# GNN layer with residual and layer norm: source rows fetched one by one for fourteen columns, shared between the sync queue and ScalarE's queue

## What was changed

Every third group from 6 to 45 (fourteen groups instead of seven) has its fourth source column fetched row by row, in three steps instead of six. In each of these steps the sync engine starts 32 row DMAs and ScalarE's queue 11 or 10. ScalarE loads its numbers in two small loads a step, each behind the first activation of a run of normalising activations, and starts one row DMA behind each of the activations that follow. The loads of node rows and of `same` move from the sync engine to ScalarE's queue, late in the step. The row numbers are kept as byte offsets (made once by VectorE), and the row DMAs address x and the output as bytes.

```diff
--- before.py
+++ after.py
...
@@ -28,8 +29,9 @@
 FIRST = 2
-BY_ROW_STEPS = (24, 20, 24, 20, 20, 20)
-BY_ROW_LAST = 42
+BY_ROW_STEPS = (32, 32, 32)
+BY_ACT_STEPS = (11, 11, 10)
+BY_ROW_FIRST, BY_ROW_LAST = 6, 45
@@ -56,10 +58,13 @@
     CHECKED = GROUPS - 2
     SPLIT = 10
     REST_ROWS = E - P * (COLS - 1)
-    assert 0 < REST_ROWS <= 2 * BY_ROW_STEPS[1] and sum(BY_ROW_STEPS) == P
-    BY_ROW = [g for g in range(len(BY_ROW_STEPS), BY_ROW_LAST + 1, len(BY_ROW_STEPS))]
-    assert BY_ROW[-1] <= BY_ROW_LAST and BY_ROW_LAST + 4 < GROUPS - 1
+    assert 0 < REST_ROWS <= 2 * BY_ROW_STEPS[1] and sum(BY_ROW_STEPS) + sum(BY_ACT_STEPS) == P
+    BY_ROW = [g for g in range(BY_ROW_FIRST, BY_ROW_LAST + 1, len(BY_ROW_STEPS))]
+    assert BY_ROW_FIRST >= len(BY_ROW_STEPS) and BY_ROW_LAST + 4 <= GROUPS
     assert E % SPLIT == 0 and N < FAR
+    ROW = 4 * D
+    x_bytes, out_bytes = (rows.rearrange("n f -> (n f)").bitcast(U8) for rows in (x, out))
     src_pad = nc.dram_tensor("src_pad", [E_PAD], I32).ap()
...
@@ -260,11 +268,12 @@
             c, g = COLS - 1, GROUPS - 1
             _, index = nc.values_load_multi_w_load_instructions(
                 out_rows[c % P:c % P + 1, first:first + n], engines=[kind],
-                min_val=0, max_val=N - 1, skip_runtime_bounds_check_because="what lies outside of the output is skipped")
+                min_val=0, max_val=ROW * (N - 1), skip_runtime_bounds_check_because="what lies outside of the output is skipped")
             eng.wait_ge(dve_normed, g + 2)
             eng.wait_ge(z_stored[g % RING], stored(g))
             for p, i in enumerate(index):
-                eng.dma_start(out[bass.ds(i, 1), :], edge_z[first + p:first + p + 1, g % EDGE_RING, QUAD - 1, :],
+                eng.dma_start(out_bytes[bass.ds(i, ROW)].rearrange("(a f) -> a f", a=1),
+                              edge_z[first + p:first + p + 1, g % EDGE_RING, QUAD - 1, :].bitcast(U8),
                               bounds_check="skip_entire_dma").then_inc(done, 16)
         def src_gathered_to(g):
@@ -284,13 +293,6 @@
                 rows = x[first_node(t):first_node(t) + NODES, :].rearrange("(p j) f -> p j f", j=ROWS)
                 sp.dma_start(node_x[:, q], rows).then_inc(x_in[q], 16)
-            def load_same(g):
-                q, n = g % RING, min(2, GROUPS - g)
-                wait(sp, sum_done, g - RING + 2)
-                row = goes_on[EDGES * g:EDGES * (g + n)].rearrange("(a w) -> a w", a=1).partition_broadcast(P)
-                sp.dma_start(same[:, q:q + n, :].rearrange("p g w -> p (g w)"), row).then_inc(same_in[q // 2], 16)
             def normed(t):
                 sp.wait_ge(act_normed, t + 1)
                 sp.wait_ge(dve_normed, t + 1)
@@ -309,13 +311,14 @@
             def load_numbers(c, what, first, n):
                 _, index = nc.values_load_multi_w_load_instructions(
-                    list_rows[c % P:c % P + 1, c // P, what, first:first + n], engines=[mybir.EngineType.SP],
-                    min_val=0, max_val=N - 1, skip_runtime_bounds_check_because="it is the number of a row of x")
+                    list_at[c % P:c % P + 1, c // P, what, first:first + n], engines=[mybir.EngineType.SP],
+                    min_val=0, max_val=ROW * (N - 1), skip_runtime_bounds_check_because="a row of x begins there")
                 return index
             def rows_by_row(to, index, first, done):
                 for p, i in enumerate(index):
-                    sp.dma_start(to[first + p:first + p + 1, :], x[bass.ds(i, 1), :]).then_inc(done, 16)
+                    sp.dma_start(to[first + p:first + p + 1, :].bitcast(U8),
+                                 x_bytes[bass.ds(i, ROW)].rearrange("(a f) -> a f", a=1)).then_inc(done, 16)
             def numbers_of(t):
@@ -387,16 +390,10 @@
             sp.dma_start(whole(goes_on), all_same[:, :]).then_inc(goes_on_out, 16)
             with nc.allow_non_contiguous_dma(reason="one destination a group"):
                 sp.dma_start(last_dst[:, :], dst_pad[1:E_PAD + 1].rearrange("(a g w) -> a g w", a=1, w=EDGES)[:, :, EDGES - 1]).then_inc(last_dst_in, 16)
-            sp.wait_ge(goes_on_out, 16)
-            load_same(0)
             load_x(2)
-            sp.wait_ge(lists_in, 16 * 6)
+            sp.wait_ge(list_at_made, 2)
             rows = numbers_of(0)
             for t in range(STEPS + 2):
-                if has_nodes(t + 3):
-                    load_x(t + 3)
-                if (t + 1) % 2 == 0 and 2 <= t + 1 < GROUPS:
-                    load_same(t + 1)
                 gather_by_row(rows)
                 if has_nodes(t - 2):
                     normed(t - 2)
@@ -423,7 +420,8 @@
                     pe.wait_ge(src_gathered[q], src_gathered_to(t - 1))
                     if t - 1 in BY_ROW:
                         k = BY_ROW.index(t - 1)
-                        pe.wait_ge(src_by_row[k % 2], 16 * P * (k // 2 + 1))
+                        pe.wait_ge(src_by_row[k % 2], 16 * sum(BY_ROW_STEPS) * (k // 2 + 1))
+                        pe.wait_ge(src_by_act[k % 2], 16 * sum(BY_ACT_STEPS) * (k // 2 + 1))
                     if t == GROUPS:
                         pe.wait_ge(rest_by_row, 16 * 2 * REST_ROWS)
                 elif what == "dst":
@@ -584,6 +582,20 @@
                     to = node_xT[:, what % 2, HIGH, :]
                 act.activation(to, turned_ps[:, place % 2, :], ACT.Copy).then_inc(turn_copied, 1)
+            def load_x(t):
+                q = t % RING
+                if t >= RING:
+                    act.wait_ge(z_done, out_place[t - RING, 3] + 1)
+                rows = x[first_node(t):first_node(t) + NODES, :].rearrange("(p j) f -> p j f", j=ROWS)
+                act.dma_start(node_x[:, q], rows).then_inc(x_in[q], 16)
+            def load_same(g):
+                q, n = g % RING, min(2, GROUPS - g)
+                wait(act, sum_done, g - RING + 2)
+                row = goes_on[EDGES * g:EDGES * (g + n)].rearrange("(a w) -> a w", a=1).partition_broadcast(P)
+                act.dma_start(same[:, q:q + n, :].rearrange("p g w -> p (g w)"), row).then_inc(same_in[q // 2], 16)
             def node_relu(t, k):
                 act.wait_ge(pre_done, NQ * t + k + 1)
@@ -604,13 +616,58 @@
                 wait(act, scale_done, t)
                 act.activation(std[:, blocks], stats[:, t % 2, blocks, 2], ACT.Sqrt, bias=eps[:, :], scale=1.0 / P).then_inc(std_done, 1)
-            def normalise(t, blocks, last=False):
+            def load_numbers(t, half):
+                for g in BY_ROW:
+                    part = t - (g - len(BY_ACT_STEPS))
+                    if 0 <= part < len(BY_ACT_STEPS):
+                        if part == 0 and half == 0 and g >= AHEAD:
+                            act.wait_ge(turned, turn_place[g - AHEAD + 1, "src"] + 1)
+                        c, n = QUAD * g + QUAD - 1, (BY_ACT_STEPS[part] + 1 - half) // 2
+                        first = sum(BY_ROW_STEPS) + sum(BY_ACT_STEPS[:part + half]) - n * half
+                        _, index = nc.values_load_multi_w_load_instructions(
+                            list_at[c % P:c % P + 1, c // P, SRC, first:first + n], engines=[mybir.EngineType.Activation],
+                            min_val=0, max_val=ROW * (N - 1), skip_runtime_bounds_check_because="a row of x begins there")
+                        return g, first, index
+                return None
+            def gather_row(rows, p):
+                if rows is not None and p < len(rows[2]):
+                    g, first, index = rows
+                    act.dma_start(src_x[first + p:first + p + 1, g % AHEAD, QUAD - 1, :].bitcast(U8),
+                                  x_bytes[bass.ds(index[p], ROW)].rearrange("(a f) -> a f", a=1)
+                                  ).then_inc(src_by_act[BY_ROW.index(g) % 2], 16)
+            def normalise_one(t, b):
+                z = block_of(t, b)
+                return act.activation(z, z, ACT.Identity, bias=shift[:, t % 2, b:b + 1], scale=scale[:, t % 2, b:b + 1])
+            def normalise(t, run, rows=None, first_row=0):
                 act.wait_ge(shift_done, t + 1)
-                for b in blocks:
-                    z = block_of(t, b)
-                    scaled = act.activation(z, z, ACT.Identity, bias=shift[:, t % 2, b:b + 1], scale=scale[:, t % 2, b:b + 1])
-                if last:
-                    scaled.then_inc(act_normed, 1)
+                for k, b in enumerate(ACT_RUNS[run]):
+                    normalise_one(t, b)
+                    gather_row(rows, first_row + k)
+            def normalise_behind_load(t, run, step_of_rows, half):
+                act.wait_ge(shift_done, t + 1)
+                blocks = ACT_RUNS[run]
+                normalise_one(t, blocks[0])
+                rows = load_numbers(step_of_rows, half)
+                for k, b in enumerate(blocks[1:]):
+                    normalise_one(t, b)
+                    gather_row(rows, k)
+                return rows
```

(46 more changed lines are left out.)

## What the kernel has to compute

```python
h = relu(concat([x[src], x[dst]], -1) @ msg_w1 + msg_b1)       # x: [100000, 128] f32
message = h @ msg_w2 + msg_b2                                  # 25000 edges, sorted by dst
messages = segment_sum(message, dst, num_segments=100000)
u = relu(concat([x, messages], -1) @ upd_w1 + upd_b1)
out = layernorm(x + u @ upd_w2 + upd_b2)                       # over the 128 features
```

## Where the time went without the edit

| | before |
|---|---|
| median of 3 runs | 739.28 us (738.67 to 740.59) |
| profiled execution | 740.22 us, its span 738.6 us |
| mean granted clock of TensorE | 0.986 |
| PE, weight loads of PE, DVE | 697.9, 581.6, 686.0 us busy (94%, 79%, 93%) |
| ACT, POOL | 652.9, 557.0 us busy (88%, 75%) |
| DMA | 148.44 MB, mean 201 GB/s |

### Its profile

How to read it: one execution, slowest core, us unless ns; L and a number is a source line. 1 busy time by engine, 2 the same in 40 slices (tenths; PEclk the granted TensorE clock), 3 DMA queues, 4 the chain that set the end, 5 groups by cost and what they waited for, 6 DMA issues and landing times. The chain is left out here.

```text
span 738.6 us, 17776 instructions
## 1 busy us (share of the span) xinstructions
PE 697.9 (94%) x4521; PEld 581.6 (79%) x4521; DVE 686.0 (93%) x1507; ACT 652.9 (88%) x1429; POOL 557.0 (75%) x589
## 2 busy tenths in 40 slices
PE   1999999999999999999999999999999999999960
PEld 1788888888888888888888888888888888888840
DVE  4799999999999999999999999999999999999961
ACT  1699999999999999999999999999999999999971
POOL 6777777777777777777777777777777777777776
PEclk9999999999999999999999999999999999999995
DMA  5755675665665665675575666576476566563332
GB/s 157 250 171 178 203 260 183 226 231 192 219 230 185 229 225 179 215 244 180 195 251 194 206 228 205 167 253 222 165 241 221 177 233 234 169 239 115 130 137 99
DMA packets 43069, 148.44 MB, mean 201 GB/s; under 512 B 15275, under 2 KB 18030, under 8 KB 30425
## 3 DMA queue, kind: packets, MB, share of 16 engines
q1 hardware_dynamic: 22323, 110.88, 41.2%
q0 software_dynamic: 18496, 36.40, 18.1%
q10 hardware_dynamic: 2148, 0.02, 0.2%
HBM read 84.71 MB, written 64.25 MB: 202 GB/s over the span
## 5 line engine op out<-in xcount | busy, mean ns | idle before, releaser
L611 ACT ACTIVATE node_z<-node_z,shift,scale 128x128 f32<-128x128 f32 x735 | 303.3, 489 | 0.0
L949 POOL DMA_INDIRECT out<-edge_z,out_t x195 | 190.7, 978 | 60.0 <-issue 58.6
L923 POOL DMA_INDIRECT dst_x<-in_x,dst_t x187 | 177.3, 948 | 57.1 <-issue 54.6
L923 POOL DMA_INDIRECT src_x<-in_x,src_t x180 | 171.7, 954 | 54.9 <-issue 51.9
L480 PEld LDWEIGHTS out_ps<-w_out,node_u 128*128 128x128 f32 x1568 | 206.7, 192 | 6.8 <-ACT node_u L593 0.7
L480 PE MATMUL out_ps<-w_out,node_u 128*128 128x128 f32 x1568 | 206.8, 275 | 0.1
L718 DVE BATCH_NORM_STATS2 stats<-node_z 128x6 f32<-128x256 f32 x392 | 149.8, 424 | 1.8
L697 DVE TENSOR_TENSOR node_xT<-turned_ps,node_xT 128x512 fp32r<-128x512 f32 x196 | 134.5, 686 | 9.1 <-ACT node_xT L585 2.6
L593 ACT ACTIVATE node_u<-pre_ps,b_u 128x512 f32<-128x512 f32 x196 | 133.9, 683 | 4.2 <-PE pre_ps L448 4.0
L713 DVE TENSOR_TENSOR node_z<-out_ps,node_x 128x512 f32<-128x512 f32 x196 | 133.2, 680 | 2.3 <-PE out_ps L480 2.2
L585 ACT ACTIVATE node_xT<-turned_ps 128x512 fp32r<-128x512 f32 x196 | 115.1, 587 | 7.3 <-PE turned_ps L440 7.3
(11 more groups left out here) (97 smaller groups left out, 968.6 us busy)
## 6 DMA issues: line engine op xcount, KB each, us to landing
node_x<-in_x SPq DMA_DIRECT2D x49, 1024.0 KB
out<-node_z SPq DMA_DIRECT2D x48, 1024.0 KB
src_x<-in_x SPq DMA_DIRECT2D x936, 0.5 KB
same<-goes_on SPq DMA_DIRECT2D x24, 256.0 KB
out<-edge_z,out_t POOLq DMA_INDIRECT x195
dst_x<-in_x,dst_t POOLq DMA_INDIRECT x187
src_x<-in_x,src_t POOLq DMA_INDIRECT x180
out<-node_z SPq DMA_DIRECT2D x1, 832.0 KB
```

The lines of the kernel that those rows point to most:

```text
L611: scaled = act.activation(z, z, ACT.Identity, bias=shift[:, t % 2, b:b + 1], scale=scale[:, t % 2, b:b + 1])
L923: pool.indirect_dma_start(to[:, j, :], None, x[:, :], bass.IndirectOffsetOnAxis(ap=index[:, c + j:c + j + 1], axis=0)).then_inc(done, 16)
L949: pool.indirect_dma_start(out[:, :], bass.IndirectOffsetOnAxis(ap=index[:, j:j + 1], axis=0), rows[:, j, :], None, bounds_check=N - 1, oob ...
```

## A guess before measuring

The prediction took GpSimd and the compute loop to run side by side at their limits, with the compute loop setting the end. It summed 739.3 - 0 (GpSimd's relief) + 2 (ScalarE's new work) = 741 us, range 736 to 757.

## On the chip

| | before | changed |
|---|---|---|
| median | 738.65 us (737.87 to 740.59, 6 runs) | 797.39 us (793.98 to 800.75, 6 runs) |
| span of the profiled execution | 738.6 us | 796.3 us |
| PE, DVE, ACT, POOL busy | 697.9, 686.0, 652.9, 557.0 us | 710.3, 694.2, 671.1, 549.0 us |

A forecast was written before the change was run, and what follows sets the result against it.

The forecast's parts named there:

- the compute loop and not GpSimd sets the end: Kernel's end: GpSimd's last seven scatters wait for the last node store, so the 8.9 us freed there buy nothing.
- row DMAs fit under activations: ScalarE's normalising activations: an issue of 0.39 us just fits behind one of 0.41 us if the sequencer runs ahead.
- 0 to 0.15 us a step: ScalarE in 42 steps: row DMAs and two number loads show this much per step, 0 to 6 us in all.
- The sync engine's term: Sync engine's rows: 32 x 0.41 = 13.1 us, fitting the step only if byte offsets make each issue cheaper.
- the saved room hides a small overrun: Sync engine before the node stores: the saved room there hides a small overrun of its row issues; no separate size.
- The prediction's own way out: ScalarE: if issues do not hide behind activations, much slower, 755 us and more; chance 0.44 for any slower outcome.

## Review

### Why the prediction was wrong

The main cause of the 58.7 us is ScalarE's number loads, two a step in 42 steps. With the numbers loaded once and every row DMA kept, the changed kernel took 744.4 us instead of 797.4; with nothing but the number loads (and one row DMA behind each) added to the kernel before, it took 765.3 us instead of 738.8.

- **Right: the compute loop and not GpSimd sets the end.** The prediction held that seven gathers fewer (8.9 us) buy nothing, since GpSimd's last seven scatters wait for the last node store. With only this part of the change, and no row DMAs for these columns at all, the kernel took 738.2 us against 738.8, and GpSimd stood idle for 8.0 us more before its last eleven scatters.
- **Right in outcome, not in its numbers: row DMAs fit under activations.** The prediction compared 0.39 us an issue with 0.41 us an activation, if the sequencer runs ahead. The 0.41 is the span of five activations over five; from start to start they are (2.03 - 0.49) / 4 = 0.385 us apart, so by its own figures an issue did not quite fit. Its 0.39 was the pace of the 20 row DMAs at the kernel's end that scatter leftover edges, before the byte offsets. In the changed kernel the issue itself took 0.23 us, one followed another on ScalarE's queue after 0.36 us (medians), and the activations kept 0.39 us. With 448 row DMAs on ScalarE's queue, but the numbers loaded once, the kernel was at 744.4 us.
- **Wrong, the step that failed: "0 to 0.15 us a step".** This term, what ScalarE's new work would cost a step, was worked out from the issues alone. The two number loads were named beside it and given no price. A load occupied ScalarE's sequencer for 1.34 us (median of 84 in the changed kernel), more than the activation that runs meanwhile could cover: the two activations around it start 0.81 and 0.66 us apart (means of the two places) instead of 0.39, and the one behind the first row DMA 0.60 us instead of 0.39. In all it is 1.18 us a step, where ScalarE had 0.9 us idle, and that idle time lies in other places of the step, in waits for VectorE and TensorE. The trace of before did have a price to go by, the sync engine's loads of 20 or 24 numbers, 1.46 us each (median, in ns):

```profile
L311 SPq TENSOR_LOAD <-list_rows x46: 1380/1456/1797, 26.2 to 645.4; - x46
```

- **Missed: the wide loads in front of a relu.** Moving the node and flag loads to ScalarE's queue had no term. Alone it costs 11.7 us. The flag load's issue holds the sequencer for 1.3 us (median) in every second step, right ahead of the fourth relu, for which TensorE waits. It is that long only just behind the start of the node store: in the traces of five kernels with the moved loads, first and last flag load of each left out, 49 of 50 flag loads issued 0.8 to 2.0 us behind one took 1.05 us or more, and 59 of the 65 elsewhere 0.55 us or less.
- **The two add up to more than their parts.** Alone they cost 26.5 and 11.7 us, together, with the rest of the change, 58.7. The delays on ScalarE do not explain this by themselves: its activations lost 58 us to the number loads alone (1.38 us in 42 steps), its relus 20 us to the moved loads alone, and in the changed kernel they lost 50 and 30 us. So a little under half to a little over half of the delay showed where each stood alone, and about three quarters where both did. Two things are seen beside it. The number loads shift ScalarE's work against the store: 20 of 23 flag loads fell just behind a store in the changed kernel and 7 of 23 with the numbers loaded once. And the sync engine, with 32 rows a step, had little room left. How much each of these adds stays open.
- **The sync engine's term was near, the room around it was not.** The prediction gave 32 rows 13.1 us, less if byte offsets made them cheaper. Most steps took 11.6 to 12.5 us (0.38 us a row, 0.43 before). But the load of 32 numbers, which stands right before the store, grew from 1.5 to 2.1 us. With ScalarE's rows and number loads off, the kernel still took 764.9 us, as the sync engine needed 14.7 us for a step and VectorE waited 19.4 us for node stores. So "the saved room hides a small overrun" held only while the sync engine ran at its best: with the numbers loaded once, a row took 0.36 us in the mean instead of 0.38 in that run, and the kernel was at 744.4 us. Why the pace differs stays open.

The prediction's own way out, 755 us and more "if the issues on ScalarE do not hide behind activations", has the size but not the cause: the row DMAs did hide.

### What to carry to other kernels

Price each kind of instruction that a sequencer gets, not only the DMAs: an issue of 0.23 us between activations of 0.39 us was free, while a load of five or six numbers into registers cost ScalarE about 0.6 us each time, though placed behind a running activation. Before work goes to a nearly full engine, ask first whether the relieved engine sets the end: here the relief was worth 0.7 us of 739. And look at what starts just ahead of a DMA or a register load on another queue: the same flag load took 0.44 us to issue or 1.3, by its distance from the node store.

### What the runs showed of the hardware

- A load of 5 or 6 numbers from SBUF to ScalarE's registers took 1.34 us (median of 84) and held the next activation back by 0.42 and 0.28 us beyond the activations' own pace (means of the two places); the DMA behind it took 0.47 us to issue instead of 0.23. The sync engine's loads took 1.4 to 1.8 us for 20 or 24 numbers and 2.1 us for 32, 0.06 to 0.08 us a number, ScalarE's 0.16 to 0.27 us a number by the place in the step. The Trainium skill, "Runtime: NRT & Kernel Launch", section "Instruction fetch mechanics", gives about 200 ns a register for register loads even in bulk; the page tells this of loads out of HBM. These loads came out of SBUF: ScalarE's small ones lie around that figure, the sync engine's larger ones at a third of it.
- A number load issued 0.1 to 0.7 us behind the start of the 1 MB node store took 1.9 to 3.0 us from activation to activation (mean 2.56); in the changed kernel the same load 5 us and more behind it took 0.39 to 1.15. So taking work off the sync engine, which let the store start earlier, made the kernel slower by 63.5 us.
- The issue of a row DMA took 0.23 us (median) on the sync engine's queue and on ScalarE's, before and after. What the byte offsets changed is the time from one to the next on the sync engine, from 0.41 to 0.32 us (medians): before, each row DMA had an arithmetic instruction on registers (FUSED_REGOPS, 0.04 us) that is gone from the trace of the changed kernel.
- The 256 KB flag load, right behind the 1 MB load of the nodes on the same queue, took 0.44 us to issue, and 1.05 to 2.0 us when it was issued 0.8 to 2.0 us behind the start of the node store on the sync engine's queue (49 of 50).
